# Two 16-head attentions: bf16 part stacks give way to fp32 scores of head pairs in row groups

**Profile.** The page is one execution under the profiler, slowest core; times in us unless marked ns, Lnnn a source line. Parts: engine busy times, 40 slices in busy tenths (PEclk is TensorE's granted clock), DMA queues, the critical chain, the costliest instruction groups (busy, mean ns, idle before and its releaser), DMA issues.

```text
span 309.7 us, 4389 instructions; the slowest of 8 cores (307.9 to 309.7 us)
## 1 busy us (share of the span) xinstructions
PE 221.3 (71%) x1490; PEld 149.7 (48%) x1490; DVE 182.0 (59%) x552; ACT 125.4 (40%) x222; POOL 57.1 (18%) x85
## 2 busy tenths in 40 slices
PE   0462000338897895889698999999886696899894
PEld 0230000213332452247444689879774296797663
DVE  3475000399987739973656465256496754576783
ACT  1201400024333532455964566565443356027460
POOL 2644000003544230310132321004000040000000
PEclk9995555555555555555957999999999579799999
DMA  6019655107350330000000396004796035000000
GB/s 114 0 29 77 65 56 62 18 1 204 97 180 3 89 112 0 0 0 3 0 1 0 57 270 224 3 0 66 89 301 207 5 53 64 2 3 0 12 0 11
DMA packets 15080, 19.18 MB, mean 62 GB/s; under 512 B 4722, under 2 KB 7994, under 8 KB 15058
## 3 DMA queue, kind: packets, MB, share of 16 engines
q1 hardware_dynamic: 14002, 17.32, 25.3%
q0 software_dynamic: 1056, 1.58, 4.6%
HBM read 14.47 MB, written 0.17 MB: 47 GB/s over the span
## 4 chain that ended last, share of the span: by engine, by line
PE 38%; DVE 24%; DMA 13%; SPq 10%; issue 6%; ACT 5%; POOL 3%; DVEq 0%; ACTq 0%; POOLq 0%
PE ps L887 9%; DMA stackK<-probs_all 7%; SPq L621 6%; PE ps L794 6%; DVE ps L1275 6%; PE ps L854 5%; PE ps L771 4%; DMA ssm<-ssm 4%; PE ps L748 3%; SPq L624 3%; DVE ssm L1375 3%; PE ps L858 2%; DVE probs_all L1301 2%; DVE ssm L1367 2%; DVE ssm L1379 2%
## 5 line engine op out<-in xcount | busy, mean ns | idle before, releaser
L887 PE MATMUL ps<-w2s,mid 128*128 128x128 f32 x384 | 60.2, 289 | 0.0
L887 PEld LDWEIGHTS ps<-w2s,mid 128*128 128x128 f32 x384 | 54.4, 200 | 6.2 <-issue 4.0
L1275 DVE CUSTOM_DVE_ANT_0 ps<-ps,mask_q 128x384 f32<-128x384 f32 (+2 forms) x64 | 30.1, 514 | 36.3 <-PE ps L748 36.0
L748 PE MATMUL ps<-stackK,stackQ 72*128 72x384 bf16 (+2 forms) x64 | 24.2, 470 | 33.5 <-DMA stackK<-probs_all 28.6
L854 PE MATMUL ps<-h2T,w1s 128*128 128x256 f32 x128 | 39.2, 421 | 0.2 <-DVE maxq L1275 0.2
L1015 ACT ACTIVATE mid<-ps,rest 128x256 f32<-128x256 f32 x64 | 28.5, 475 | 25.2 <-PE ps L854 25.1
L1153 POOL TENSOR_TENSOR ssm<-ssm 128x512 f32<-128x512 f32 x16 | 20.3, 1266 | 97.5 <-DVE ssm L1379 97.5
L794 PE MATMUL ps<-probs_all,vAug 128*16 128x128 f32 (+1 forms) x384 | 30.0, 403 | 6.4 <-ACT o_sb L986 3.2
L973 ACT ACTIVATE probs_all<-ps 128x512 f32<-128x512 f32 x40 | 23.1, 595 | 24.5 <-PE ps L771 24.1
L748 PEld LDWEIGHTS ps<-stackK,stackQ 72*128 72x128 bf16 x64 | 7.6, 134 | 43.6 <-DMA stackK<-probs_all 30.2
L1046 ACT ACTIVATE ssm<-ssm,negA 128x512 f32<-128x512 f32 x16 | 11.3, 719 | 42.5 <-DVE ssm L1354 29.8
(11 more groups left out here) (200 smaller groups left out, 319.3 us busy)
## 6 DMA issues: line engine op xcount, KB each, us to landing
w1s<-in_w SPq DMA_DIRECT2D x16, 256.0 KB, 5.4
w2s<-in_w SPq DMA_DIRECT2D x16, 256.0 KB, 5.8
bias_kT<-scr SPq DMA_DIRECT2D x4, 1024.0 KB, 12.4
stackQ<-probs_all SPq DMA_DIRECT2D x9, 128.0 KB
stackK<-probs_all POOLq DMA_DIRECT2D x6, 128.0 KB, 10.9
ssm<-ssm POOLq DMA_DIRECT2D x12, 64.0 KB, 4.6
stackQ<-ssm SPq DMA_DIRECT2D x18, 32.0 KB
rest<-in_rest SPq DMA_DIRECT2D x1, 472.0 KB
```

Of the source, the lines that this page charges most:

```text
L748: ins = nc.tensor.matmul(ps[:, ring_bank(("max", l, f)), c:c + n], sQ[l][0:KR, h, tile(i)], sK[l][0:KR, h, T - n:T] if l else sK[l][0:KR, ...
L887: ins = nc.tensor.matmul(ps[:, out_bank(l, a, e), tile(i)], mid[:, m + P * i:m + P * (i + 1)], w2s[:, e, ft, :], start=(ft == 0 and i == 0 ...
L1275: ins = nc.vector.tensor_tensor_reduce(out=o, in0=o, in1=extra, scale=1.0, scalar=LOWEST, op0=ALU.add, op1=ALU.max, accum_out=maxq[:, l, m ...
```

**Timings so far.**

| what | us |
|---|---|
| median of 3 runs | 315.04 (313.05 to 315.32) |
| the profiled execution | 311.57, span of its slowest core 309.7 |
| TensorE busy | 221.3 (71%) |
| VectorE busy | 182.0 (59%) |
| ScalarE busy | 125.4 (40%) |
| GpSimd busy | 57.1 (18%) |
| on the chain that ended last, by engine | PE 38%, DVE 24%, DMA 13%, SyncE's queue 10% |

**Computes.**

```python
# layer 0: s = scan(xn) @ Wout.T; g = silu(block(xn)), and in block:
scores = einsum('bhqd,bhkd->bhqk', q, k) / hd ** 0.5      # hd = 8, 16 heads
attn = softmax(where(causal, scores, -inf), axis=-1)
o = einsum('bhqk,bhkd->bhqd', attn, v)
a = o @ Wo + bo + x
# ... layer norm, routing to 2 of 8 experts, gelu experts, + a
x = x + s * g
# layer 1: offsets 0..64 and 96, 128, 192 before each query
scores = einsum('bhnd,bhnod->bhno', q, K_all) * scale + pos_bias.T
alpha = softmax(where(valid, scores, -inf), axis=-1)
out = einsum('bhno,bhnod->bhnd', alpha, V_all)
s = (out * sigmoid(xn @ Wgate.T + bgate)) @ Wout.T + bout
x = x + s * silu(experts(xn))
```

**Change tried.** Q and k stay fp32. The projection weights are spread so that head j of a group of four lands on partitions 32j to 32j+7; row 32j+8 of k holds ones, and of q minus the maximum. Two heads of a group are multiplied one after the other into two banks, each from its own row group. Layer 0's causal mask is added by TensorE with an identity product, VectorE then reduces two banks at a time. The maxima stand in columns of `maxP` that a transposition puts on the row that they are subtracted from. The splits, the stacks and their DMAs are gone. Units take two heads and up to 512 columns in two banks, so exponentials cover two banks; buffers of probabilities alternate by group. Each engine has an order of its own, written out as a list. The cut diff:

```diff
-PARTS = 3
-VW = 16
+VW = 9
-                def projections(l, a):
...
-                    nc.tensor.matmul(ps[:, ring_bank(("k", l, a)), 0:nk], wk[l], aT, start=True, stop=True)\
-                        .then_inc(k_ps[l], 1)
...
+                def queries_and_keys(l, a, g):
...
+                    nc.tensor.matmul(ps[:, bank, 0:HW], wkp[:, P * g:P * (g + 1)], kT, start=True, stop=True,
+                                     skip_group_check=True)
...
+                    nc.tensor.matmul(ps[:, bank + 1, 0:nq], wqp[:, P * g:P * (g + 1)],
+                                     ownT[:, tile(a)] if l else kT, start=True, stop=True,
+                                     skip_group_check=True).then_inc(qk_ps[l], 1)
...
                 def max_scores(l, f):
...
-                        ins = nc.tensor.matmul(ps[:, ring_bank(("max", l, f)), c:c + n], sQ[l][0:KR, h, tile(i)],
-                                               sK[l][0:KR, h, T - n:T] if l else sK[l][0:KR, h, 0:n], start=True, stop=True, skip_group_check=True)
...
+                                nc.tensor.matmul(ps[:, b, n - P:n], ident_bf[:], mask_q[:], start=True, stop=False,
+                                                 skip_group_check=True)
+                    for i, c in tiles_:
+                        n = keys_of(l, i)
+                        for j in (0, 1):
+                            r = rows_of(2 * p + j, HD)
+                            ins = nc.tensor.matmul(ps[:, bank + j, c:c + n], sQ[l][r, g, tile(i)],
+                                                   sK[l][r, g, T - n:T] if l else sK[l][r, g, 0:n], start=l == 1,
+                                                   stop=True, skip_group_check=True)
+                    ins.then_inc(s1_ps[l], 1)
...
                 def unit_scores(l, u):
...
+                    for kt, c, w in blocks(l, a, part):
+                        for j in (0, 1):
+                            r = rows_of(2 * p + j, HD + 1)
+                            ins = nc.tensor.matmul(ps[:, bank + j, c:c + w], sK[l][r, g, tile(key_place(l, kt))],
+                                                   sQ[l][r, g, q.stop - w:q.stop], start=True, stop=True,
+                                                   skip_group_check=True)
...
-                def split(l, a):
...
+                def queries_scaled(l, a, g):
...
+                    nc.vector.tensor_scalar(sQ[l][:, g, queries(l, a)], ps[:, ring_bank(("qk", l, a, g)) + 1, 0:nq],
+                                            SCALE, bvec[:, g, 2 * l:2 * l + 1], ALU.mult, ALU.add)\
+                        .then_inc(q_ready[l], 1)
...
                 def row_max(l, f):
...
-                        ins = nc.vector.tensor_tensor_reduce(out=o, in0=o, in1=extra, scale=1.0, scalar=LOWEST,
-                                                             op0=ALU.add, op1=ALU.max,
-                                                             accum_out=maxq[:, l, m:m + 1])
...
+                            ins = nc.vector.tensor_reduce(maxP[:, g, i % HT, max_columns(p)], ps[:, bank:bank + 2, c:c + n],
+                                                          AX.X, ALU.max)
...
+                def minus_maxima(l, a, g):
+                    q = sQ[l][:, g, queries(l, a)]
+                    dve.wait_ge(small_ps, small("turn", l, a, g))
+                    nc.vector.tensor_tensor(q, q, ps[:, SMALL_BANK, 0:P * ntiles(l)], ALU.subtract)\
+                        .then_inc(small_free, 1)
```

More of the change, by code:

```diff
@@ L29 @@
 BC_BANK = 7
[L32 to L72, removed]
-}
@@ L272, in build, with steps @@
+def steps(engine):
+    r = []
+    for word in ORDER[engine].split():
+        name, *at = word.replace(":", ",").split(",")
+        r.append((name, *(int(i) for i in at)))
+    return r
 def build(nc, d, out):
@@ L308, in build @@
         ones_row = sb("ones_row", [1, P])
-        ones_bf = sb("ones_bf", [H, T], BF16)
+        ident_bf = sb("ident_bf", [P, P], BF16)
         minus_half = sb("minus_half", [P, NT])
-        mask_q = sb("mask_q", [P, T], BF16)
+        mask_q = sb("mask_q", [P, P], BF16)
+        one8 = sb("one8", [P, 1])
+        bvec = sb("bvec", [P, G, 4])
+        wqp = sb("wqp", [P, G * P])
+        wkp = sb("wkp", [P, G * P])
         front = sb("front", [P, d["front"].shape[1]])
@@ L461, in build @@
         fills = ([], [])
-        for h in range(0, H, 4):
-            fills[0].extend([[(h, 0, 0), (h, 1, P), (h + 1, 0, 3 * P)], [(h + 1, 1, 0), (h + 2, 1, 2 * P)],
-                             [(h + 2, 0, 0), (h + 3, 0, P), (h + 3, 1, 2 * P)]])
-        NFA = len(fills[0])
-        for h in range(H):
-            fills[0].extend([[(h, 2, 0)], [(h, 3, 0)]])
-        for h in range(0, H, 2):
-            fills[1].append([(h, 0, 0), (h + 1, 0, 2 * P)])
-        NFN = len(fills[1])
-        fills[1].extend([[(h, 1, 0)] for h in range(H)])
+        for a in range(HALVES):
+            for g in range(G):
+                for p in range(2):
+                    if a == 0:
+                        fills[0].append((a, g, p, [(0, 0), (1, P)]))
+                    else:
+                        fills[0].extend([(a, g, p, [(2, 0)]), (a, g, p, [(3, 0)])])
+                    fills[1].append((a, g, p, [(a, 0)]))
@@ L499, in build @@
-        pv_at = {(l,) + s: i for l in range(2) for i, s in enumerate(pvs[l])}
-        def width(l, a, kt):
-            return HW if l == 0 and kt <= HT * a else P
-        def diagonal(u):
-            a, g, kt, j, nh = units[0][u]
-            return kt >= HT * a
-        diagonals = [u for u in range(len(units[0])) if diagonal(u)]
-        order = steps(dict(fills=fills, NFA=NFA, NFN=NFN, turns=turns, units=units, pvs=pvs, pv_after=pv_after,
-                           fills_for=fills_for, TH=TH, G=G, NF=NF, FT=FT, E=E, N=N, HALVES=HALVES, chunks=LAGS // LCH))
@@ L523, in build, with fills_for @@
-        ring_at = {s: i for i, s in enumerate(ring_of)}
+        def fills_for(l, a, g):
+            return max(i for i, f in enumerate(fills[l]) if f[:2] == (a, g)) + 1
+        units, pvs = ([], []), ([], [])
+        for a in range(HALVES):
+            for g in range(G):
+                for part in range(a + 1):
+                    units[0].extend((a, g, part, p) for p in range(2))
+                    pvs[0].append((a, g, part))
+                units[1].extend((a, g, 0, p) for p in range(2))
+                pvs[1].append((a, g, 0))
@@ new lines, in build, with blocks, columns @@
+        pv_at = {(l,) + s: i for l in range(2) for i, s in enumerate(pvs[l])}
+        unit_at = {(l,) + s: i for l in range(2) for i, s in enumerate(units[l])}
+        def blocks(l, a, part):
+            if l == 1:
+                n = HT * (a + 1)
+                return [(kt, P * (n - 1 - kt), P) for kt in range(n)]
+            return [(2 * part, 0, HW), (2 * part + 1, HW, P if part == a else HW)]
+        def columns(l, a, part):
+            return sum(w for _, _, w in blocks(l, a, part))
@@ new lines, in probs_for, with probs_free @@
+        def probs_for(l, a, g, part):
+            if l == 1:
+                return probs1[a][g % 2]
+            return probs_diag[g % 2] if part == a else probs_full
+        def probs_free(engine, l, a, g, part):
+            if l == 0 and part < a:
+                if g >= 1:
+                    engine.wait_ge(pv_done[0], pv_at[0, a, g - 1, part] + 1)
+            elif l == 1 and G * a + g < 2:
+                engine.wait_ge(pv_done[0], len(pvs[0]))
+            elif G * a + g >= 2:
+                before = divmod(G * a + g - 2, G)
+                engine.wait_ge(pv_done[l], pv_at[l, before[0], before[1], before[0] if l == 0 else 0] + 1)
@@ new lines, in build, with ring_width @@
+        diagonals = [u for u, (a, g, part, p) in enumerate(units[0]) if part == a]
+        SMALL_STEPS = ("bvec", "turnx", "projv", "turn", "out", "flatT", "attout", "turnh", "route", "wT", "b2", "sout")
+        def ring_width(s):
+            if s[0] in ("qk", "max", "unit"):
+                return 2
+            return 1 if s[0] in ("gate", "mm1") or s[:2] == ("bias", 5) else 0
+        small_of, ring_of, ring_at = {}, [], {}
+        for s in steps("PE"):
+            if s[0] in SMALL_STEPS:
+                small_of[s] = len(small_of) + 1
+            w = ring_width(s)
+            if w == 2 and len(ring_of) % 2:
+                ring_of.append(None)
+            if w:
+                ring_at[s] = len(ring_of)
+                ring_of.extend([s] * w)
@@ L536, in ring_wait @@
         def ring_wait(pe, step):
-            i = ring_at[step] - len(RING_BANKS)
-            if i >= 0:
-                s = ring_of[i]
+            before = []
+            for i in range(ring_at[step], ring_at[step] + ring_width(step)):
+                i -= len(RING_BANKS)
+                while i >= 0 and ring_of[i] is None:
+                    i -= len(RING_BANKS)
+                if i >= 0 and ring_of[i] not in before:
+                    before.append(ring_of[i])
```

(236 more changed lines are left out.)

548 lines of the change are left out of this document (158 added, 390 removed).

**Outcome.** Slower: a run takes 5.9% more time than it did.

The changed kernel takes 332.91 us (median of four executions, 332.49 to 351.05) against 314.05 us before. The ratio is 1.0589 (95% interval 1.0498 to 1.0681), taken from the fast executions alone, since in others, as in that of 351.05 us, cores are granted a lower clock and take longer. The kernel is slower by 6%, where 281 us was forecast.

The account below looks back on a forecast made before the run.

Parts of the forecast that it names:

- The gain: Scattered q and k copies before both layers' attention: removing them saves 46 us.
- the two parts, 38 and 8 us: Time saved without the q and k scatter: 38 us before the first attention, 8 us in the second layer.
- the 12 us charged for TensorE: TensorE's added work, about 30 us in layer 0, charged at 12 us after what hides behind VectorE or returns.
- The surcharge of layer 0's scores: Layer 0's score products in fp32: 0.25 us more for each of 80 times 512 columns, 20 us in all.
- The bf16 price: A bf16 score product of 512 columns on TensorE, in a stretch at half clock: 0.63 us.
- Masks and projections: Mask products and wider projections on TensorE: put at 10 us, within about 30 us of added work.
- some of it hides: Part of TensorE's added work hides behind VectorE, whose masked maxima become plain reductions; with what returns, 18 us.
- The way to the other side: Layer 0: head pairs don't overlap at half clock, adding 90 us, half hidden; about 325 us. Slower by over 1%: 0.11.

**Why the prediction was wrong.**

The main cause of the slowdown is TensorE's fp32 score products. At half clock a product of 256 fp32 columns takes 0.85 us and one of 512 stacked bf16 columns 0.46, nearly four times as much per column; two heads side by side give only part of that back (2.01 us for two heads' 512 columns). Through most of them the clock is at half, as it was in the first attention of the kernel before; with 32 rows in place of 8 or 9 it rose to 0.67 to 0.91 between 58 and 120 us. Their busy time went from 64 to 116 us, and TensorE's from 71 to 93% of the span. With q and k held in bf16 alone, so that each score product takes one pass, the kernel took 272.1 us where the change takes 332.9.

- **The gain was about right.** The prediction took 46 us off for the scattered copies of q and k parts: the first scores at 20 us where they came at 58, and 8 us in layer 1. They now start in time (at 16.9), TensorE's idle time fell by 65 us, and with the scores in bf16 and the masks and three quarters of the spread projections left out the kernel took 264.5 us, 49 below the kernel before. TensorE was busy 8 us less than before in that run, and the two parts, 38 and 8 us, were not measured apart.

- **The step that failed is the 12 us charged for TensorE.** They were about 30 us of added work less what hides or returns; TensorE's busy time rose by 86. Three errors are in the 30:
  - The surcharge of layer 0's scores was too low. The bf16 price, 0.63 us per 512 columns, was the mean duration of single records; three in a row took 1.38 us, 0.46 each, and over layer 0 the kernel before spent 46.0 us on 80 times 512 columns, 0.58 each. The changed kernel spent 77.3, 0.97 each, against 0.88 forecast. The surcharge was 0.39 and not 0.25 us, and layer 0's score products grew by 31 us and not 20.
  - Layer 1 has no term. Its score products grew by 20 us, and its stretch from 260 to 280 now has a granted clock of 0.50 on the slowest core, where 0.94 stood between 250 and 265 before.
  - Masks and projections were put at 10 us. They are 10.8 and 22.3, and the transpositions of maxima add 5.8.

  That some of it hides, 18 us by the forecast, was of about the right size. If the gain is taken at 46 us, 86 us of added busy time would have made the span 40 us longer; it grew by 21, so by this estimate 19 hid. This may be luck: VectorE, behind whose reductions it was to hide, is busy only 4 us less than before, and expert products lifted nothing before 140 us.

- **Expert products did not lift the clock where it mattered.** The prediction let them fill gaps and raise the clock during the attention. Until 140 us there are none, since the first waits for the attention of the first half of the tokens; from 58 up to there the clock is 0.50 although TensorE was busy all the time. With 32 rows of each row group instead of 8 or 9, and nothing else changed, the clock between 58 and 120 was 0.67 to 0.91 on the eight cores and eight executions took 294 to 314 us; with 16 rows 0.50 to 0.53 and 326.8 us. The Trainium skill (TensorE: Matmul & The Clock Gate, "What's actually happening") says that the gate follows how busy the engine has lately been. This trace does not bear that out for busy time as the profile counts it: 82 us at 100% left the clock at half, and more rows of zeros raised it.

- **The way to the other side was half right.** It said that the pairs would not overlap while the clock stayed at half, for about 325 us. The time was near by luck: the clock did stay at half, but the pairs overlap. At half clock one product of 256 columns takes 0.85 us, so two heads' 512 columns would take 3.4 us one after the other; they took 2.01, where a perfect overlap is 1.7. The Trainium skill (TensorEngine Tiling (Array Packing), "Key Properties") says that different tiles of the array can multiply in parallel; the trace agrees, with about 0.3 us lost per pair of heads.

- **It was not the orders.** Each engine's new order stayed in every experiment, also in those of 264.5 and 272.1 us. What the orders would be worth on the kernel before was not tried.

**What to carry to other kernels.**

When a change frees an engine's idle time and gives that same engine more work, forecast both on that engine: here 65 us of idle time went and 86 us of busy time came, and the kernel got slower although the gain was forecast well. Price the work at the clock that the stretch will be granted, from rows in a full queue and not from one record's duration, and count every product that the new layout needs (masks, wider projections, transpositions), not only the large ones. Where row groups hold few rows, try running the product over the whole group with zeros: it costs no columns, and here the time was 19 to 39 us lower. With it the change was level with the kernel before or faster: 294.1 to 313.8 us beside 314.5 to 317.5 on one chip, 296.9 and 313.2 us beside 312.2 to 316.5 on another.

**What the runs showed that was not expected.**

Rows of zeros raised TensorE's granted clock: at the same columns and passes, it was 0.50 on all eight cores with 8 or 9 rows, 0.50 to 0.53 with 16 and 0.67 to 0.91 with 32 (58 to 120 us). In layer 1, from 215 to 255 us, it was 0.83 to 0.96 with 32 rows. The clock differs from core to core and from run to run of the same kernel, and so does the time: cores of one execution finished between 281.1 and 312.0 us. And with the 128-row projections of three groups gone, the mean clock was 0.726 and not 0.742, and the kernel gained 4.8 us where 13 to 18 were expected; that the missing work slowed what was left is likely, but not shown. What decides at which moment a core's clock rises was not settled.
